# A two-layer graph network whose row gathers are given an upper bound for their indices

### What is the reference?

```python
def _L0_gnn_ref(x, edge_index, edge_attr, W, b, eps):
    src, dst = edge_index[0], edge_index[1]
    msg = jax.nn.relu(x[src] + edge_attr)
    agg = jax.ops.segment_sum(msg, dst, num_segments=x.shape[0])
    h = (1.0 + eps) * x + agg
    return jax.nn.relu(h @ W.T + b)

def _L1_gnn_ref(h, e, src, dst, W1, b1, W2, b2):
    x = jnp.concatenate([h[src], h[dst], e], axis=1)
    m = jax.nn.relu(x @ W1 + b1) @ W2 + b2
    return jax.ops.segment_sum(m, dst, num_segments=h.shape[0])

x = _layernorm(x + _L0_gnn_ref(x, edge_index, edge_attr_64, ...))
x = _layernorm(x + _L1_gnn_ref(x, edge_weight1, src, dst, ...))
```

### Which lines change?

Each gather gets two more arguments: the largest index that is let through (`N_PAD - 1`, the last row of the table), and the order that a row with a larger index is left out with no error raised. Nothing else is touched; no index of this case is larger.

```diff
                     pool.indirect_dma_start(
                         out=gat[:, u, j * D:(j + 1) * D], out_offset=None, in_=table[:, :],
                         in_offset=bass.IndirectOffsetOnAxis(ap=idx[:, u, j:j + 1], axis=0),
+                        bounds_check=N_PAD - 1, oob_is_err=False,
                     ).then_inc(gathered[u], 16 if j + 1 < tiles else 16 * (TILES + 1 - tiles))
```

### What did one profiled run look like?

How to read it: one execution, slowest core, us unless ns; L and a number is a source line. 1 busy time by engine, 2 the same in 40 slices (tenths; PEclk the granted TensorE clock), 3 DMA queues, 4 the chain that set the end, 5 groups by cost and what they waited for, 6 DMA issues and landing times.

```text
span 4164.8 us, 43057 instructions
## 1 busy us (share of the span) xinstructions
PE 2018.6 (48%) x11769; PEld 1877.6 (45%) x11770; DVE 1139.8 (27%) x2293; ACT 579.4 (14%) x729; POOL 3151.5 (76%) x3133
## 2 busy tenths in 40 slices
PE   1323233333323332333466665766666666566666
PEld 1323233223323332333365665765656666565565
DVE  2212122222212221222233333333333233333333
ACT  0101011011101110111111111211111121111111
POOL 6777777777777777777577777777777777777776
PEclk9555555555655555565556665566666666666565
DMA  8222222222222222222111111111111111111111
GB/s 140 60 51 60 51 60 60 53 58 60 60 54 59 60 60 51 60 60 60 30 29 32 28 32 30 30 32 32 28 32 32 28 32 32 32 28 32 31 32 26
DMA packets 275090, 188.97 MB, mean 45 GB/s; under 512 B 186961, under 2 KB 197713, under 8 KB 275077
## 3 DMA queue, kind: packets, MB, share of 16 engines
q0 software_dynamic: 100032, 102.63, 13.1%
q1 hardware_dynamic: 134848, 58.67, 5.8%
q10 hardware_dynamic: 40197, 27.53, 2.7%
HBM read 169.17 MB, written 12.87 MB: 44 GB/s over the span
## 4 chain that ended last, share of the span: by engine, by line
POOL 73%; issue 23%; ACTq 1%; DMA 1%; POOLq 1%; PE 0%; DVE 0%; DVEq 0%; ACT 0%
POOL gat L343 73%; ACTq L380 1%; DMA sum<-zeros 1%; POOLq L253 0%; PE z_ps L485 0%; PE sum_ps L478 0%; POOLq L349 0%; PE wide_ps L507 0%; DMA gat<-in_x,idx 0%; DVE x_b L664 0%; DMA gat<-A_dram,idx 0%; DMA B_dram<-AB_b 0%; DVE stats L651 0%; ACT msg L399 0%; DVE hT L685 0%
## 5 line engine op out<-in xcount | busy, mean ns | idle before, releaser
L343 POOL DMA_INDIRECT gat<-A_dram,idx x1563 | 1605.2, 1027 | 505.4 <-issue 505.4
L343 POOL DMA_INDIRECT gat<-in_x,idx x1563 | 1545.3, 989 | 486.6 <-issue 475.7
L478 PE MATMUL sum_ps<-hot,msg 128*64 128x96 f32 (+1 forms) x6272 | 989.1, 344 | 1424.5 <-ACT msg L399 1424.0
L478 PEld LDWEIGHTS sum_ps<-hot,msg 128*64 128x64 f32 (+1 forms) x6272 | 905.5, 211 | 1479.6 <-ACT msg L399 1256.2
L536 PE MATMUL z_ps<-B_win,attr 96*128 96x64 f32 x3136 | 579.8, 365 | 28.3 <-ACT attr L438 28.3
L536 PEld LDWEIGHTS z_ps<-B_win,attr 96*128 96x128 f32 x3136 | 575.1, 283 | 39.8 <-issue 38.8
L399 ACT ACTIVATE msg<-gat 128x512 f32<-128x512 f32 x392 | 245.4, 629 | 2280.7 <-DVE gat L674 1337.1
L526 PE MATMUL wide_ps<-ident,hot 128*96 128x128 f32 x1568 | 330.0, 386 | 440.9 <-DVE hot L622 440.9
L526 PEld LDWEIGHTS wide_ps<-ident,hot 128*96 128x96 f32 x1568 | 258.3, 179 | 488.9 <-DVE hot L622 337.5
L674 DVE TENSOR_TENSOR gat<-gat,attr 128x512 f32<-128x512 f32 x196 | 138.1, 705 | 1179.1 <-DMA gat<-in_x,idx 1179.1
L622 DVE TENSOR_TENSOR hot<-dst_rel,window 128x768 f32<-128x768 f32 x392 | 372.8, 951 | 97.1 <-issue 74.6
(11 more groups left out here) (64 smaller groups left out, 439.0 us busy)
## 6 DMA issues: line engine op xcount, KB each, us to landing
attr<-in_ea SPq DMA_DIRECT2D x196, 256.0 KB
gat<-in_x,idx POOLq DMA_INDIRECT x1563
gat<-A_dram,idx POOLq DMA_INDIRECT x1563
idx<-in_src SPq DMA_DIRECT2D x392, 4.0 KB
B_win<-B_dram SPq DMA_DIRECT2D x196, 24.0 KB, 1.7
sum<-zeros ACTq DMA_DIRECT2D x1, 3209.4 KB
sum<-zeros ACTq DMA_DIRECT2D x1, 3160.0 KB
x_b<-in_x ACTq DMA_DIRECT2D x14, 224.0 KB, 3.0
```

Of the source, the lines that this page charges most:

```text
L343: pool.indirect_dma_start(out=gat[:, u, j * D:(j + 1) * D], out_offset=None, in_=table[:, :], in_offset=bass.IndirectOffsetOnAxis(ap=idx[: ...
L478: mm = pe.matmul(sum_ps[u % 2][0:rows, 0:WIN], msg[:, u, j, 0:rows], hot[:, u, j, :], start=(j == 0), stop=(j == TILES - 1))
```

### What were the times without the change?

| what | value |
|---|---|
| time, two executions | 4166.1 and 4175.12 us, median 4170.61 us |
| span of the profiled execution | 4164.8 us |
| GpSimd (POOL) busy | 3151.5 us, 76% |
| TensorE matmul (PE) busy | 2018.6 us, 48% |
| VectorE (DVE) busy | 1139.8 us, 27% |
| ScalarE (ACT) busy | 579.4 us, 14% |
| DMA queue of the gathers | 100,032 packets, 102.63 MB, 13.1% of 16 engines |

### Did it help?

New time over old: 1.0413, so slower.

| | before | after |
|---|---|---|
| time, median | 4170.61 us | 4344.38 us (4342.81 to 4345.94) |
| ratio to before | | 1.0413, interval 1.0385 to 1.0441 |
| span of the profiled execution | 4164.8 us | 4344.1 us |
| GpSimd busy | 3151.5 us | 3332.9 us |
| instructions in the trace | 43,057 | 46,183 |

What follows compares the result with a forecast made beforehand. The prediction took GpSimd's gathers to bound the kernel. Its one counted term, 38 ns x 3,126 = 119 us, gave 4171 + 119 = 4290 us, with a range from 4155 to 4650 us.

Steps and rivals of the forecast that it cites:

- What bounds the kernel: GpSimd's two groups of 1,563 gathers hold 4142.5 of 4164.8 us; every nanosecond on a gather is paid 3,126 times.
- No change in the transfers: In the gathers' transfers, all indices are real rows, so the same 128 rows of 256 bytes move.
- Setting the bound costs nothing: In the 0.30 us gap between gathers, a step that sets the bound hides behind the running gather; counted as nothing.
- The main cause: In GpSimd's 0.94 us of making descriptors for a gather, the bound adds 38 ns, x 3,126 = 119 us.
- A comparison for each index: In GpSimd's descriptor making, each index's 7.4 ns grows by a twentieth, 0.37 ns, or 47 ns for 128, less with overlap.
- A faster path for silent gathers: In GpSimd's handling of bounded, silent gathers, 30 ns less for each would give 4077 us; chance of faster 0.13.
- The way to no change: GpSimd's descriptor code already compares each index against some limit; a gather stays 0.94 us, the time 4171 us; chance 0.35.
- The slow path: In GpSimd's descriptor code, a branch for each index adds 150 ns a gather, giving 4640 us; chance of slower overall 0.52.

### Why was the prediction right in its outcome, and wrong in its price and the reason for it?

**What bounds the kernel: right.** The prediction said that GpSimd's gathers and the issue time behind them fill the whole span, so that a change of one gather is paid 3,126 times. The busy time of the gathers grew by 181.5 us, their idle time fell by 1.7 us, and the span grew by 179.3 us.

**No change in the transfers: right.** No index lies beyond the bound, and the gathers' queue moved 102.63 MB before and after.

**Setting the bound costs nothing: right, and shown.** The prediction counted nothing for small sequencer work in the 0.30 us between two gathers. The changed kernel does set a register ahead of each gather, 29 ns long, and the gap stayed at 0.30 us. With the register set once, ahead of all gathers, the kernel took 4343.64 us, against 4344.38 us for the change as it stands.

**The main cause: GpSimd takes 53 ns longer for a gather that names a bound.** The median gather went from 944 to 997 ns in both layers, 53 ns x 3,126 = 166 of the 181.5 us. The prediction had this step, but sized it at 38 ns, 119 us, which gave 4290 instead of 4344 us; the size was a guess that no row had priced. The remaining 16 us had no term: the prediction counted every gather at 0.94 us, though the means before were 989 and 1027 ns. They lie in long gathers, over 0.1 us above the median, of which the trace counts 480 instead of 432. All but one of these, before and after, ran beside a VectorE instruction with two inputs in SBUF; no run tried whether that is their cause.

**A comparison for each index: wrong.** The prediction took the 0.94 us to be work on 128 indices, and the bound to add a twentieth to each. In a run whose gathers fetched 128, 96, 64 and 32 rows, without a bound in the first layer and with it in the second, they took 0.95, 0.92, 0.91 and 0.87 us without the bound and 1.01, 0.98, 0.95 and 0.92 us with it. By the medians the bound's price is 57 ns at 128 rows and still 43 ns at 32, where a price for each index alone would be a quarter, so most of it is paid once for an instruction. The base was wrong as well: taking away 96 of 128 rows saves 0.08 us, about 0.8 ns for a row, so most of the 0.94 us is fixed. That 38 ns came near 53 ns is luck: a twentieth of 0.8 ns for each of 128 rows would be about 5 ns a gather (an estimate from these durations).

**A faster path for silent gathers: no.** The prediction gave faster a chance of 0.13 on this ground. With a bound that raises an error a gather takes 1.010 us, and the kernel 4392.74 us. Silence is thus 13 ns cheaper than the error form, but only among bounded gathers; no bound at all is cheapest, at 0.944 us.

**The way to no change: no.** The prediction's strongest way to the other side was that the descriptor code always compares against some limit, and that naming one changes only a value. A gather's 53 ns more at the median, and 52 ns at the shortest (940 to 992 ns), rule that out. The slow path that it feared, 150 ns a gather, isn't there either.

The trace of the changed kernel has more GpSimd time for the same bytes: the price is paid on the engine that issues the gathers, not in their transfer. The profile lists their queue as software_dynamic, and the Trainium skill, in "DMA: Bandwidth & Descriptors", section "SWDGE vs HWDGE vs iDMA", says of DMAs issued from GpSimd: "SWDGE is "software" because a Q7 core runs C++ to compute the descriptor bytes." (A descriptor tells a DMA engine what to move; SWDGE is this software way of making them.) The trace agrees in so far as the 53 ns are GpSimd's and 102.63 MB move either way; that they go into the making of descriptors is argued, not shown.

What stays open is which work of a bounded gather takes the 53 ns. Reading the register, setting up the comparison, and a comparison of a fixed number of places whatever the rows would all look the same in these records, and no run here takes them apart. Whether a part of the price grows with the rows, as 57 ns at 128 and 43 ns at 32 suggest, is open too.

### What carries over to other kernels?

Where GpSimd's gathers follow each other without a wait, the price of one instruction times its count is the price of the kernel: a bound on indices that are known to be in range cost 4.1% here and changed nothing that was fetched. If a bound is needed, the silent form was the cheaper one, by 13 ns a gather. As the time of a gather hardly depended on its rows, cutting rows out of gathers saves little; fewer gathers with full rows should save more, which no run here tried.

### What did the runs show of the hardware that was not expected?

- An indirect gather of 32 rows held GpSimd for 0.87 us, and one of 128 rows for 0.95 us: a quarter of the rows took 8% off.
- A bound added 57 ns to a gather of 128 rows and 43 ns to one of 32; at 128 rows the form that reports an error added 13 ns more with no index beyond the bound.
- A register MOVE of 29 ns between two gathers left the 0.30 us between them as it was.
- Of 3,126 gathers, 432 lasted over 0.1 us above the median of 944 ns, and 431 of these ran beside a VectorE instruction with two inputs in SBUF. None of the 226 gathers that met only a tensor_tensor with an input in PSUM was long. That the one causes the other wasn't tried.
